# A feature-interaction tower for a recommender: product rows as (field, value) pairs, nine tables looked up by two-digit numbers, fp32 layers

### What does this kernel compute?

```python
e = jnp.stack([tbl_0[ids[:, 0]], ..., tbl_15[ids[:, 15]]], axis=1)    # (2048, 16, 16) fp32
A = jnp.repeat(r_x0, s, axis=1)                                       # r_x0: (2048, 39, 16), s = 16
Bm = jnp.repeat(e, f, axis=2).reshape(b, s * f, d)                    # f = 39, d = 16
z = jnp.einsum('bnh,bnd,nk,khd,kd->bkh', A, Bm, alpha, w, hv[..., 0])  # n = 624
h = jnp.concatenate([z.reshape(2048, 256), dense_ctx], axis=1)        # dense_ctx: (2048, 16)
h = jnp.maximum(h @ W_top1 + b_top1, 0.0)                             # (272, 512)
h = jnp.maximum(h @ W_top2 + b_top2, 0.0)                             # (512, 256)
y = h @ W_top3                                                        # (256, 1)
```

### What was edited?

A product row is now one (field, embedding value) pair, with the 16 h along the columns. There are 256 first pairs, in two tiles of 128 rows (eight looked-up tables in the outer tile; seven gathered tables and the ninth looked-up one in the inner tile), and 38 values that reach into a second field, spread over three h parts in a leftover tile of 114 rows and six columns of 256. x0 comes from memory already repeated by pair. An id of a looked-up table is cut into its low seven bits and the rest: one matmul with the one-hot of the low digit reads 8 candidate rows of 16 values, DVE keeps those of the right high digit, and small products fold them into place. The digits are computed on DVE, stored to DRAM and read back broadcast to all partitions. The products overwrite x0 in a ring of six buffers. Both layers are plain fp32 matmuls for all groups. All engines' programs are rewritten; the core of the new code, `-` lines left out:

```diff
+LOOKED_UP = [1, 3, 8, 12, 14, 2, 15, 9, 11]
+GATHERED = [0, 4, 5, 6, 7, 10, 13]
+NL, NG = len(LOOKED_UP), len(GATHERED)
+LAST = NL - 1
...
+STEPS = [0, 1, 2, 3, "rest0", 4, 5, 6, "rest1", 7, 8]
...
+        onehot = sb("onehot", [P, NL, QB], BF16)
+        masked = sb("masked", [P, NSTEP - 1, QB])
+        masked_last = sb("masked_last", [P, 2, QB])
...
+            sp.wait_ge(digits_ready, 4)
+            for d_out, tile in ((low_d, low_h), (high_d, high_h)):
+                sp.dma_start(d_out[0:8, :].rearrange("n (c j) -> (n c) j", c=16), tile[:, 0, :]).then_inc(digits_out, 16)
+                sp.dma_start(d_out[8:9, :].rearrange("n (c j) -> (n c) j", c=16), tile[0:16, 1, :]).then_inc(digits_out, 16)
+            sp.wait_ge(digits_out, 64)
+
+            def load_digits(q):
+                cols = slice(q * QB, (q + 1) * QB)
+                if q >= 2:
+                    sp.wait_ge(onehot_ready, NL * (q - 1))
+                sp.dma_start(lows[:, q % 2, :, :], low_d[:, cols].unsqueeze(0).broadcast_to([P, NL, QB])).then_inc(
+                    lows_in[q % 2], 16)
+                if q >= 2:
+                    sp.wait_ge(masked_ready, NSTEP * (q - 1))
+                sp.dma_start(highs[:, q % 2, :, :], high_d[:, cols].unsqueeze(0).broadcast_to([P, NL, QB])).then_inc(
+                    highs_in[q % 2], 16)
+
+            def load_main(g, tile, a):
+                u = main_unit(g, tile, a)
+                if u >= RING:
+                    sp.wait_ge(contracted, u - RING + 1)
+                elif u >= RING - 2:
+                    sp.wait_ge(split_done, 3)
+                sp.dma_start(xm[:, u % RING, :, :].rearrange("p h b -> p (h b)"), x0_main[g, tile, a]).then_inc(
+                    xm_in[u % RING], 16)
...
+            load_digits(0)
+            for tile, ns in enumerate(REST_TILES):
+                for at, n in enumerate(ns):
+                    sp.dma_start(high_rest[32 * at:32 * at + 32, tile, :],
+                                 high_d[n:n + 1, :].broadcast_to([32, B])).then_inc(rest_in, 16)
+            load_main(0, 0, 0)
+            load_main(0, 0, 1)
+            load_digits(1)
+            load_main(0, 1, 0)
+            load_main(0, 1, 1)
+            load_left(0)
             sp.dma_start(w1z_sb[:, :, :], w1z.rearrange("(a p) n -> p a n", p=P)).then_inc(mlp_in, 16)
+            sp.dma_start(w1d_sb[:, :, :], w1d.rearrange("p (a n) -> p a n", a=2)).then_inc(mlp_in, 16)
             sp.dma_start(w2_sb[:, :, :], w2.rearrange("(a p) n -> p a n", p=P)).then_inc(mlp_in, 16)
+            sp.dma_start(dense_sb[:, :], dense_t).then_inc(mlp_in, 16)
...
+            def make_onehot(q, n):
+                if n == 0:
+                    dve.wait_ge(lows_in[q % 2], 16 * (q // 2 + 1))
+                    if q >= 1:
+                        dve.wait_ge(looked, NSTEP * q)
+                dve.tensor_scalar(onehot[:, n, :], lows[:, q % 2, n, :], low_row, None, ALU.is_equal).then_inc(onehot_ready, 1)
+
+            def take_rows(q, j):
...
+                ps = look_ps[(NSTEP * q + j) % 2]
+                dve.scalar_tensor_tensor(out[0:n], digits[0:n], rows[0:n], ps[0:n, :], ALU.is_equal,
+                                         ALU.mult).then_inc(masked_ready, 1)
...
+                if tile == 0:
+                    dve.wait_ge(outer_copied, g // 2 + 1)
+                    value = outer_ps[:, g % 2 * GB:(g % 2 + 1) * GB]
+                else:
+                    dve.wait_ge(inner_copied, g + 1)
+                    value = inner_ps[:, 0:GB]
+                x = xm[:, u % RING, :, :]
+                dve.tensor_tensor(x, x, value.unsqueeze(1).broadcast_to([P, 8, GB]), ALU.mult).then_inc(product_ready, 1)
...
             for g in range(GROUPS):
+                multiply(g, 1, 0)
+                multiply(g, 1, 1)
+                multiply_left(g)
+                q = g // 2 + 1
+                if q < QUARTERS:
+                    if g % 2 == 0:
+                        for n in range(5):
+                            make_onehot(q, n)
+                        for j in range(6):
+                            take_rows(q, j)
+                    else:
+                        for n in range(5, NL):
+                            make_onehot(q, n)
+                        for j in range(6, NSTEP):
+                            take_rows(q, j)
+                if g < GROUPS - 1:
+                    multiply(g + 1, 0, 0)
+                    multiply(g + 1, 0, 1)
...
+            def look_up(q, j):
+                what, at = STEPS[j], NSTEP * q + j
+                if at >= 2:
+                    pe.wait_ge(masked_ready, at - 1)
+                ps = look_ps[at % 2]
+                if what in ("rest0", "rest1"):
+                    ns = REST_TILES[REST_AT.index(j)]
+                    pe.wait_ge(onehot_ready, NL * q + max(ns) + 1)
+                    for c in range(PARTS):
+                        for i, n in enumerate(ns):
+                            first = NL * P + 32 * REST.index(n)
+                            last = pe.matmul(ps[32 * i:32 * i + 32, :], parts[:, c, first:first + 32], onehot[:, n, :],
+                                             start=(c == 0), stop=(c == PARTS - 1), skip_group_check=True)
+                else:
+                    pe.wait_ge(onehot_ready, NL * q + what + 1)
+                    for c in range(PARTS):
+                        last = pe.matmul(ps[:, :], parts[:, c, what * P:(what + 1) * P], onehot[:, what, :],
+                                         start=(c == 0), stop=(c == PARTS - 1))
+                last.then_inc(looked, 1)
+
+            def fold_outer(q):
+
+                pe.wait_ge(masked_ready, NSTEP * q + LAST_STEP)
+                if q >= 1:
+                    pe.wait_ge(product_ready, main_unit(2 * q - 1, 0, 1) + 1)
+                for t in range(2):
+                    for c in range(4):
+                        pe.matmul(outer_ps[32 * c:32 * c + 32, :], fold[:, t, :], masked[:, STEP_OF[2 * c + t], :],
+                                  start=(t == 0), stop=False, skip_group_check=True)
+                for c in range(4):
+                    last = pe.matmul(outer_ps[32 * c:32 * c + 32, :], fold_rest[:, c, :], masked[:, REST_AT[c // 2], :],
+                                     start=False, stop=True, skip_group_check=True)
+                last.then_inc(folded, 1)
+
+            def place_inner(g):
+
+                pe.wait_ge(masked_ready, NSTEP * (g // 2) + LAST_STEP + 1)
+                if g >= 1:
+                    pe.wait_ge(product_ready, main_unit(g - 1, 1, 1) + 1)
+                pe.matmul(inner_ps[:, 0:GB], fold_last, masked_last[:, g // 2 % 2, g % 2 * GB:(g % 2 + 1) * GB],
+                          start=True, stop=False, skip_group_check=True).then_inc(last_folded, 1)
+                pe.wait_ge(gathered[g % 2], gathered_by(g))
+                for t in range(TPG):
+                    last = pe.matmul(inner_ps[0:NG * D, t * P:(t + 1) * P], e_all[:, g * TPG + t, :], ident,
+                                     start=False, stop=True, skip_group_check=True)
                 last.then_inc(transposed, 1)
...
+                for r in range(2):
+                    for c in range(4):
+                        last = pe.matmul(z_ps[32 * c:32 * c + 32, a * GB:(a + 1) * GB], coef[:, 8 * a + 2 * c + r, :],
+                                         xm[:, u % RING, 2 * c + r, :], start=(tile == 0 and a == 0 and r == 0), stop=False,
+                                         skip_group_check=True)
...
+                for n, (u, m) in enumerate(LBLOCKS):
+                    last = pe.matmul(z_ps[32 * (m % 4):32 * (m % 4) + 32, m // 4 * GB:(m // 4 + 1) * GB],
+                                     coef_l[0:LROWS, n, :], xl[0:LROWS, g % 2, u, :], start=False, stop=True,
+                                     skip_group_check=True)
...
+            def layer1(m):
+                if m >= 1:
+                    pe.wait_ge(y_ready, m)
+                for a in range(2):
+                    for i in range(2):
+                        pe.matmul(h1_ps[i][:, a * GB:(a + 1) * GB], w1d_sb[32 * i:32 * i + 32, a, :],
+                                  dense_sb[32 * i:32 * i + 32, m * GB:(m + 1) * GB], start=(a == 0), stop=False,
+                                  skip_group_check=True)
+                pe.wait_ge(z_copied, m + 1)
+                for i in range(2):
+                    for a in range(2):
+                        for k in range(2):
+                            cols = slice((2 * i + a) * P, (2 * i + a + 1) * P)
+                            last = pe.matmul(h1_ps[i][:, a * GB:(a + 1) * GB], w1z_sb[:, k, cols], z_sb[:, k, :],
+                                             start=False, stop=(k == 1), skip_group_check=True)
+                    last.then_inc(h1_summed, 1)
+
+            def layer2(m):
+                pe.wait_ge(h1_ready, 2 * m + 2)
+                for a in range(2):
+                    for c in range(N1 // P):
```

(218 more changed lines are left out.)

766 lines of the change are left out of this document (265 added, 501 removed).

### What does the profiler show before the change?

How to read it: one execution, slowest core, us unless ns; L and a number is a source line. 1 busy time by engine, 2 the same in 40 slices (tenths; PEclk the granted TensorE clock), 3 DMA queues, 4 the chain that set the end, 5 groups by cost and what they waited for, 6 DMA issues and landing times. The chain is left out here.

```text
span 254.1 us, 5619 instructions
## 1 busy us (share of the span) xinstructions
PE 176.6 (69%) x2426; PEld 134.7 (53%) x2426; DVE 171.3 (67%) x218; ACT 80.5 (32%) x219; POOL 156.1 (61%) x151
## 2 busy tenths in 40 slices
PE   0296066969886779899797409932990597099994
PEld 0285066859663447677564307710870375076873
DVE  0999225974989999999689049607840973496821
ACT  2416781114950025011741150133116020603032
POOL 2689877877877777877787777737777770000000
PEclk9999555555775899999999957985897599559999
DMA  6999999998000059169119504920790096000000
GB/s 233 281 243 243 198 234 213 204 292 295 8 5 9 9 129 207 18 138 198 21 26 227 98 6 103 212 35 6 157 187 9 9 216 125 0 0 3 0 3 1
DMA packets 12052, 29.23 MB, mean 115 GB/s; under 512 B 4316, under 2 KB 7260, under 8 KB 9980
## 3 DMA queue, kind: packets, MB, share of 16 engines
q1 hardware_dynamic: 5212, 20.22, 36.3%
q10 hardware_dynamic: 2160, 7.34, 10.3%
q0 software_dynamic: 4656, 1.32, 4.3%
HBM read 28.86 MB, written 0.01 MB: 114 GB/s over the span
## 5 line engine op out<-in xcount | busy, mean ns | idle before, releaser
L336 POOL DMA_INDIRECT e_all<-tbl,ids_sb x144 | 154.6, 1074 | 51.9 <-issue 47.0
L700 PE MATMUL bank<-prod,coef 128*32 128x256 f32 x640 | 47.8, 421 | 40.0 <-DVE prod L602 40.0
L602 DVE TENSOR_TENSOR prod<-x_main,bank 128x2048 f32<-128x2048 f32 x32 | 72.5, 2280 | 2.4 <-issue 1.3
L539 DVE TENSOR_SCALAR onehot<-ids_h,masks_sb 125x1024 bf16<-125x1024 f16 x128 | 54.6, 487 | 13.8 <-PE bank L659 13.2
L659 PE MATMUL bank<-parts,onehot 125*128 125x48 bf16 x1024 | 45.6, 199 | 23.7 <-DVE onehot L539 17.5
L659 PEld LDWEIGHTS bank<-parts,onehot 125*128 125x128 bf16 x1024 | 42.0, 109 | 31.0 <-DVE onehot L539 10.7
L700 PEld LDWEIGHTS bank<-prod,coef 128*32 128x32 f32 x640 | 18.3, 117 | 54.5 <-DVE prod L602 41.6
L427 ACT ACTIVATE spread<-e_all 128x128 f32<-128x128 f32 (+3 forms) x128 | 28.8, 323 | 39.3 <-DMA e_all<-tbl,ids_sb 39.3
L573 DVE SCALAR_TENSOR_TENSOR splits<-bank,splits 128x512 fp32r<-128x512 f32 x12 | 8.3, 689 | 38.0 <-ACT splits L438 38.0
L707 PE MATMUL bank<-splits 128*128 128x256 f32 x96 | 26.6, 308 | 0.4 <-ACT splits L455 0.4
L708 PE MATMUL bank<-splits 128*128 128x256 f32 x96 | 25.5, 297 | 0.0
(11 more groups left out here) (52 smaller groups left out, 134.4 us busy)
## 6 DMA issues: line engine op xcount, KB each, us to landing
x_main<-x_m SPq DMA_DIRECT2D x16, 512.0 KB
x_last<-x_l SPq DMA_DIRECT2D x8, 1024.0 KB
prod<-ids_t ACTq DMA_DIRECT2D x14, 512.0 KB, 10.8
e_all<-tbl,ids_sb POOLq DMA_INDIRECT x144
spread<-dense_t SPq DMA_DIRECT2D x8, 128.0 KB
prod<-small_tables SPq DMA_DIRECT2D x1, 512.0 KB, 5.2
w1z_sb<-w1z SPq DMA_DIRECT2D x1, 512.0 KB
w_sb<-w SPq DMA_DIRECT2D x1, 512.0 KB
```

Source lines behind the costliest of these rows:

```text
L336: pool.indirect_dma_start(out=e_all[:, t * E + s * D:t * E + (s + 1) * D], out_offset=None, in_=tables[s], in_offset=bass.IndirectOffsetOn ...
L539: dve.tensor_scalar(onehot[:, at % SLOTS, :], ids_h[:, n, a * HALF:(a + 1) * HALF], row_sb[:, i:i + 1], None, ALU.is_equal).then_inc(oneho ...
L602: dve.tensor_tensor(prod[:, c, :, :], x0[:, p, :, :], value_bank(g, c // 2)[:, c % 2 * GB:(c % 2 + 1) * GB].unsqueeze(1).broadcast_to([P, ...
L700: last = pe.matmul(z_ps[p][32 * q:32 * q + 32, a * GB:(a + 1) * GB], coef[:, c, 4 * a + q, :], prod[:, c, 4 * a + q, :], start=(c == 0 and ...
```

### What were the times without the change?

| what | before |
|---|---|
| median of 3 runs | 253.52 us (253.37 to 254.12) |
| profiled execution, span | 254.1 us |
| PE busy | 176.6 us, 69% |
| DVE busy | 171.3 us, 67% |
| ACT busy | 80.5 us, 32% |
| GpSimd (POOL) busy | 156.1 us, 61% |
| DMA | 29.23 MB, mean 115 GB/s |

### Faster or slower?

Change in run time: -8.7%.

The changed kernel takes 231.31 us (median of 4 runs, 230.92 to 232.06) against 253.82 us of the kernel before (253.37 to 254.48). The ratio is 0.913, with a 95% interval of 0.910 to 0.916. The profiled execution has a span of 229.9 us.

A forecast was written before the change was run, and what follows sets the result against it. TensorE was taken as the bound, with transfers just beside it: 46 us start + 6 x 23 + 2 x 17 for the groups + about 12 for the last layers and store, near 229 us, range 208 to 251.

The forecast's parts named there:

- the main cause: Old kernel: GpSimd's 18 gathers set the pace, about 24 us per group; with 14 they stop being the bound.
- the new bound: Changed kernel's groups: TensorE becomes the bound, about 21 us per group, 23 with waits between PE and DVE.
- the start: Before the first group: digits go out and return, TensorE waits for layer weights behind some 12 MB of loads, about 46 us.
- The groups: All eight groups: six with lookups at 23 us each, the last two without lookups at 17 each.
- The work of TensorE alone: Per group: layers, dense part, contraction, leftover rows, placing and spreading, third layer, lookups and folding, about 21 us.
- the 2 us of waits: Per group: waits between PE and DVE raise TensorE's about 21 us to 23.
- the fp32 product: TensorE's layers: a round of fp32 products 256 wide takes 0.43 us, an estimate; both layers 6.8 us per group.
- The leftover rows: TensorE's work on the leftover rows in each group: 2.2 us.
- The end: After the last group: the last layers and the store, about 12 us.
- just beside TensorE: Transfers as the other bound: nearly 5.9 MB per group at 250 to 295 GB/s, 20 to 24 us.
- The danger that was named: Groups: clock falls to 0.5-0.8 while transfers run near 220 GB/s; 27 us each, about 257 us; slower overall 0.10.
- The gathers: GpSimd: 112 gathers at about 1.35 us spacing take some 151 us and end near 162 us.

The follow-up runs named there:

- both edits: Changed kernel with TensorE's wait for the layer weights moved behind group 0's contraction and 18 gathers per group instead of 14: 220.7 us (219.5 to 222.2).

### Why was the prediction right in its sum, and where its terms were off?

The kernel became faster because GpSimd's gathers no longer set its pace. Before, each group waited for 18 gathers of about 1.3 us, and from 145 us on groups followed after 22.8 to 23.9 us, while from 125 to 200 us DVE and TensorE were busy for less than two thirds of the time. With four gathers per group taken out of the old kernel and nothing else, groups followed after 14.2 us and the time fell from 253.8 to 213.9 us. That is the main cause, and the prediction named it.

The change does not get the whole of those 40 us. It ends at 231.3, 22.5 us below the old time, because it buys the missing rows with work on TensorE. A group now takes 20.3 to 22.5 us on TensorE, busy 24.5 of 25 us. That TensorE is the new bound, as forecast, is shown by two runs: with 1.83 us of layer products left out per group, the groups became 1.7 us shorter and the kernel took 219.1 us; with half of the x0 bytes left out after the start, it took 232.3 us, no less than with all of them.

Where the time was gained can be read from the traces, whose spans are 254.1 and 229.9 us. The first group begins at 62.5 us (its placing) instead of 64.7 (its spread copy), so the start is about as long as before. From there to the start of the last group it takes 138.6 us instead of 150.8, and what follows takes 28.8 us instead of 38.7. So 9.9 of the 24.2 us lie behind the start of the last group. In the old kernel with 14 gathers per group the same three parts are 63.6, 112.1 and 36.6 us: what the change gives away against it is in the groups.

The step that failed is the start, put at 46 us. The first group's placing began at 62.5 us. The forecast had the right wait, for the layer weights behind x0 in the queue, but sized it by about 12 MB of loads, which within 46 us is a rate of 260 GB/s from the first moment. The first 25 us moved only 145 GB/s. SyncE's queue shows where it stood: nothing was issued from 5.9 to 9.85 us, while the digits went out to be read back, and then six small broadcast loads of the high digits held the issuing from 10.9 to 21.9 us. Against 260 GB/s that stretch lacks 2.9 MB, about 10 us at the 302 GB/s of the next one, as an estimate. The last of the four loads landed at 62.4 us, 16.5 us later than forecast. Moving TensorE's wait for them behind the first group's contraction took the kernel to 219.3 us, so the wait was worth 12 us of the end by the medians, and 14.8 us by the spans of the traces. Why the first transfers took as long as they did was not separated further.

The groups were put at 23 us with lookups and 17 without, 172 us in all. They took 154.3 us from the first placing (62.5 us) to the last group's layer (216.8 us). With lookups and layers they are 21.6 us on average (22.5 and 20.3 in turn), and the first group, which has no layers beside it, takes only 15 us where 23 was taken. The last two take 15.7 us each. So 8.0 of the 17.7 us too many are the first group, 7.0 the five next and 2.6 the last two. The work of TensorE alone, summed to 21 us per group, was good; the 2 us of waits between TensorE and DVE on top of it were not there, as TensorE stands still for only 0.5 of 25 us. Of the terms, the fp32 product was put at 0.43 us a round and measured 0.46: a layer of eight takes 3.65 us. The leftover rows take 1.5 us instead of 2.2. The end, put at 12 us, took 13. The sum came within 3 us because a start 16.5 us too short and groups 17.7 us too long cancel each other. That is luck, and not a sign that the terms were good.

The transfers were put "just beside TensorE", at 20 to 24 us per group with at most 295 GB/s. This size was wrong: slices of the trace reach 423 GB/s, and between 100 and 185 us the transfer engines are 79% busy with waits for free buffers in between. With the wait for the weights later, 367 GB/s were moved from 75 to 100 us; at that rate the 5.9 MB of a group take 16 us, as an estimate. The Trainium skill, in "DMA: Bandwidth & Descriptors", section "Where 436 GB/s comes from", puts the ceiling of the fabric at 435 GB/s and the memory's share of a core at about 358. The 423 GB/s of this case lies above the second figure and near the first.

The danger that was named, a granted clock of 0.5 to 0.8, came only after TensorE had waited. It was 0.57 from 41 to 62.5 us, in the long wait, stayed at 0.50 for the first 5.5 us of the first group's work, where the two products of the placing took 1.19 us against 0.59 at the second group, and was 1.00 from 75 to 225 us. Earlier it was 0.50 from 28 to 33 us, in lookups behind a wait of 5.78 us. In the old kernel the mean from 150 to 175 us was 0.77, with TensorE waiting for products, and it was 1.00 in the same stretch once four gathers per group were gone. The Trainium skill, in "TensorE: Matmul & The Clock Gate", section "HAM oscillation — how this bites in real kernels", describes waits for data between bursts of products that let the clock fall to half; the traces agree. The forecast of 257 us took the low clock for a state of its own beside the transfers; here it went with the waits, and it was gone where TensorE was busy 24.4 of 25 us.

The gathers were forecast to end near 162 us by a spacing of 1.35 us, and ended at 144.8 with 1.26. That points to something that the prediction did not see: the changed program gathers faster, and not only less. With 18 gathers per group put back the kernel took 231.2 us, and its 144 gathers ran from 3.5 to 185.9 us, while those of the old kernel ran from 7.7 to 209.3. Of the 23.4 us in between, 4.2 are the later start, 3.4 a pause at 167 us, and 15.9 lie in single gathers that took longer than the usual 0.94 us (19.1 us beyond it in all, against 3.2). Most of the slow ones ran beside DVE's wide one-hot passes, which the change replaces by fewer and narrower ones; that the passes slow the gathers was not tested by a run of its own. So four gathers fewer per group are what frees the old program, but the changed one, as it stands, is as fast with all 18. They begin to matter once its start is shorter: with the late wait for the weights it took 219.3 us, and with both edits 220.7 us, with a wait of 2.14 us for gathered rows at the last group.

### What carries over to other kernels?

When one engine sets the pace, the gain of relieving it is bounded by the pace of the next one, and that is measured by leaving the work out: here 40 us were to be had and 22.5 were kept. Sum the new bound's work by group from the durations of like instructions, but walk the first group: which load does it wait for, what stands ahead of that load in the queue, and does the first group use it at all? A wait should stand at the first use; 12 us lay here in a wait one stage too early. And a pace per instruction that is read in one program need not hold in the next: 144 gathers took 201.6 us in the one and 182.4 in the other.

### What did the runs show of the hardware?

Consecutive bf16 products of 512 columns stand 0.43 us apart at the start of the changed kernel, by their weight loads (20.72, 21.15, 21.58 us), and 0.22 us apart later, where three of them fill 0.82 us (at 119.63 us) and six 1.48 us:

```profile
20.34 2.72 PE L630 MATMUL bank<-onehot,parts 128*128 128x512 bf16 x6 [2.99 <-DVE onehot L518]
117.20 1.48 PE L630 MATMUL bank<-onehot,parts 128*128 128x512 bf16 x6 [0.20 <-DVE masked L541]
```

The Trainium skill, in "TensorE: Matmul & The Clock Gate", section "Back-to-back issue gap", gives for an isolated product the columns over the clock plus 2.5 ns, 216 ns for 512 columns at 2.4 GHz, and about 131 ns for a sustained stream. The later products agree with the first figure and not with the second. The early ones fit 1.2 GHz (512 columns in 0.43 us), though the profile shows a granted clock of 1.00 up to 27 us. The six at 28.84 us, where it shows 0.50, fill the same 2.74 us. So the 1.00 that the rows show for the first stretch of this trace is not borne out by its own products.

A gather of 128 rows by GpSimd came each 1.25 us in steady stretches of both programs (0.94 us busy, 0.30 us between), whether the transfers beside it moved 90 or 300 GB/s. In the first 80 us of the kernel before 47 gathers were started, one each 1.57 us. Some take over 3 us, and begin and end with a run of DVE's one-hot passes:

```profile
21.23 3.33 POOL L336 DMA_INDIRECT e_all<-tbl,ids_sb  x1 [0.30 <-issue]
21.19 3.25 DVE L539 TENSOR_SCALAR onehot<-ids_h,masks_sb 125x1024 bf16<-125x1024 f16 x8
```

In that kernel 49 gathers ran beside such passes, and 34 of them took more than 1.00 us; of the other 95, four did. In the changed kernel with 18 gathers it was five of 144. The trace shows the coincidence; no run took the passes out while the gathers stayed.
